# Rows of B by DRAM, next chunk's step sizes inside the gate products, and PSUM-resident norm and routing in a two-layer decoder

### What is the reference?

```python
# third block: experts, one chosen for each token
logits = x @ gate_w.T; sel = argmax(logits); out = experts[sel](x * sigmoid(max(logits)))
# fourth block: selective scan, 512 inner channels, 16 states, per batch of 1024 tokens
x_branch, z_branch = split(x @ in_proj_w.T)
x_conv = silu(causal_conv4(x_branch) + conv_b)
dt_lr, B_ssm, C_ssm = split(x_conv @ x_proj_w.T, [16, 32])
dt = softplus(dt_lr @ dt_proj_w.T + dt_proj_b)
def step(h, t):
    h = exp(dt[t] * A) * h + (dt[t] * x_conv[t]) * B_ssm[t]
    return h, einsum("dn,n->d", h, C_ssm[t])
y = (scan(step) + x_conv * D) * silu(z_branch) @ out_proj_w.T
# fifth block: 16-head attention on 77 context keys
# sixth block: silu(h w1) * (h w2) -> gelu(h1) -> gelu(h2) -> w3, width 1024
```

### What was edited?

VectorE calculates the next chunk's step sizes before the gate products of the present turn and their product with the input between the second and third of them, into PSUM banks 0 and 1. The rows of B go to DRAM with those of C and come back spread by DMA into SBUF; the spreads on TensorE, the three-part bf16 split of B and its ring of banks are gone. In a turn, state 5 (then state 6) is scanned before the first (second) half of the first softmax tile's work where it came after. The gelu of the second hidden layer's first half comes before the scaling of its second half. In the first stage, the norm after attention and the routing work in PSUM in place of SBUF copies, the epsilon is added on POOL, the last expert pair's norm of a turn comes before a part of the linear attention, and the experts' weights are asked for before the wait for the scattered rows.

```diff
+            def residual_ln_psum(self, dve, c, name, resid, k, dst):
+                ps = two(self.ring.filled(dve, c, name))
+                dve.tensor_tensor(ps, ps, resid[:], ALU.add)
+                dve.drain()
+                self.moments_dve(dve, ps, eps=False)
+                self.ring.free(self.apply_dve(dve, c, k, ps, dst), name)
...
+            bs = alloc(lb, "bs", [P, 2, 2, CH])
+            wdt = psum[:, 0:2, :].rearrange("p b (k n) -> p (b k) n", k=2)
...
                     for i in range(TT):
                         slot = q % PAIRS * TT + i
-                        row = sp.value_load(table[0:1, 0, slot:slot + 1], min_val=0, max_val=BATCH * REGION - P)
-                        sp.dma_start(xg[:, place(q), i, :], rows_dram[bass.ds(row, P), :]).then_inc(s_e_in[place(q)], 16)
                         e = sp.value_load(table[0:1, 1, slot:slot + 1], min_val=0, max_val=NE - 1)
                         sp.dma_start(we[:, place(q), i, :], t["e_W"][bass.ds(e, 1), :, :].rearrange("e p n -> (e p) n")
                                      ).then_inc(s_e_in[place(q)], 16)
+                    if q % PAIRS == 0:
+                        sp.wait_ge(s_sent, (q // PAIRS + 1) * CPB * TT * 16)
+                    for i in range(TT):
+                        slot = q % PAIRS * TT + i
+                        row = sp.value_load(table[0:1, 0, slot:slot + 1], min_val=0, max_val=BATCH * REGION - P)
+                        sp.dma_start(xg[:, place(q), i, :], rows_dram[bass.ds(row, P), :]).then_inc(s_e_in[place(q)], 16)
...
-                def c_spread(c, k):
-                    if k >= 2:
-                        SM["hc"].wait(sp, c, 2 * k - 2)
-                    elif not isinstance(c, int) or c:
-                        SM["hc"].wait(sp, c - 1, NST - 2 + 2 * k)
-                    pair_in(k)
+                def bc_spread(c, k):
+                    for used, dst, first, s in (("scanned", bs, 0, s_bs), ("hc", cs, NST, s_cs)):
+                        if k >= 2:
+                            SM[used].wait(sp, c, 2 * k - 2)
+                        elif not isinstance(c, int) or c:
+                            SM[used].wait(sp, c - 1, NST - 2 + 2 * k)
+                        pair_in(dst, first, k, s)
...
-                    X.residual_ln(dve, c, "ao", x_1, 1, x_2[:, :, 0:D])
+                    X.residual_ln_psum(dve, c, "ao", x_1, 1, x_2[:, :, 0:D])
...
-                def split_bc(c, ring, rc):
-                    ps = ring.filled(dve, rc, "xd")[:, 0:CH]
-                    dve.tensor_copy(xd_f[0:64, :], ps[0:64, :])
-                    dve.tensor_copy(xd_r[32:64, :], ps[32:64, :])
-                    dve.tensor_copy(xd_r[64:P, :], ps[64:P, :])
...
+                def rows_kept(c, ring, rc):
+                    ps = ring.filled(dve, rc, "xd")[0:XP, 0:CH]
+                    ring.free(dve.tensor_copy(xd_f[:], ps), "xd")
                     SM["xd"].by(dve.drain())
...
                 def states(c, ns):
                     for n in ns:
-                        name = f"B{n // 2}"
-                        row = two(b_ring.filled(dve, c, name))[:, n % 2, :]
-                        ins = dve.tensor_tensor(b_n, wdt[:], row.unsqueeze(1).to_broadcast([P, KI, CH]), ALU.mult)
-                        if n % 2:
-                            b_ring.free(ins, name)
+                        k = n // 2
+                        if n % 2 == 0:
+                            dve.wait_ge(s_bs[k % 2], (c * (NST // 4) + k // 2 + 1) * 16)
+                        dve.tensor_tensor(b_n, wdt, bs[:, k % 2, n % 2].unsqueeze(1).to_broadcast([P, KI, CH]), ALU.mult)
...
# VectorE, a turn
-                    if scan:
-                        step_sizes(it)
                     gate_y(c)
...
-                        states(it, range(3, 5))
+                        states(it, range(3, 6))
                     centre(c, 0)
                     if scan:
-                        states(it, range(5, 6))
+                        states(it, range(6, 7))
                     sums(c, 0)
                     if scan:
-                        states(it, range(6, 9))
+                        states(it, range(7, 9))
                     centre(c, 1)
...
                         mlp_norm(c - 1)
-                    up(c, range(NP))
+                    if nxt:
+                        step_sizes(it + 1)
+                    up(c, range(0, 2))
+                    if nxt:
+                        weighted()
+                    up(c, range(2, NP))
...
# ScalarE, a turn
                     if prev:
+                        gelus(c - 1, h0, [0])
                         scale_in(c, "d", h0, "v_s4", [2, 3])
-                        gelus(c - 1, h0)
+                        gelus(c - 1, h0, [1])
...
# TensorE, a turn (and in the passage)
-                    if scan:
-                        spread(it, [1])
...
# TensorE, first stage
-                    qkvg(it, 1, "k")
+                    qkvg(it, 1, "kg")
                     if late is not None:
...
-                    qkvg(it, 1, "gv")
+                    qkvg(it, 1, "v")
```

More of the change, by code:

```diff
@@ L53 @@
 INNER, NST, DTR, TAPS = 512, 16, 16, 4
+XP = DTR + 2 * NST
 KI = INNER // P
-BC = 2 * NST
-PARTS = 3
 ROW = D + 1
@@ L668, in decoder @@
             cs = alloc(lb, "cs", [P, 2, 2, CH])
-            dtr, c_rows = xd_f[0:DTR, :], xd_f[32 + NST:32 + 2 * NST, :]
+            dtr, bc_rows = xd_f[0:DTR, :], xd_f[DTR:XP, :]
+            wdt = psum[:, 0:2, :].rearrange("p b (k n) -> p (b k) n", k=2)
             b_n = psum[:, 2:4, :].rearrange("p b (k n) -> p (b k) n", k=2)
             softplus = xbuf[:, :, TAPS - 1:]
-            s_c, s_c_out, s_cs = sem("c_rows_landed"), sem("c_rows_out"), [sem(f"c_spread_{i}") for i in range(2)]
+            s_bc, s_bc_out = sem("b_c_rows_landed"), sem("b_c_rows_out")
+            s_bs, s_cs = ([sem(f"{r}_spread_{i}") for i in range(2)] for r in "bc")
             wb.update((n, alloc(lb, "sb_" + n, [P, *WB[n]])) for n in ("f_w1", "f_w2"))
@@ L684, in decoder @@
             pre_ring = make_ring("first", [("xd", "dve", 1), ("dt0", "act", 1), ("dt1", "act", 1), ("left out", None, 1)], 0, turns=1)
-            b_ring = make_ring("b", [(f"B{k}", "dve", 1) for k in range(NST // 2)], 0, 2)
             def body_ring(tag, base, turns, after, prev, states, nxt):
@@ L833, in _, with bc_first, pair_in @@
                             tiles_in(q + PLACES)
-                def c_first(c):
+                def bc_first(c):
                     if not isinstance(c, int) or c:
-                        for s in s_cs:
+                        for s in s_bs + s_cs:
                             sp.wait_ge(s, c * (NST // 4) * 16)
-                            sp.sem_inc(s_c_out, 1)
+                            sp.sem_inc(s_bc_out, 1)
                     SM["xd"].wait(sp, c, 1)
[L842 to L850, removed]
-                def c_spread(c, k):
-                    if k >= 2:
-                        SM["hc"].wait(sp, c, 2 * k - 2)
-                    elif not isinstance(c, int) or c:
-                        SM["hc"].wait(sp, c - 1, NST - 2 + 2 * k)
-                    pair_in(k)
+                    sp.dma_start(bc_dram[:, :], bc_rows).then_inc(s_bc, 16)
+                    sp.wait_ge(s_bc, c * 16 + 16)
+                    sp.sem_inc(s_bc_out, 1)
+                    bc_spread(c, 0)
+                def pair_in(dst, first, k, s):
+                    sp.dma_start(dst[:, k % 2].rearrange("p n t -> p (n t)"),
+                                 bc_dram[first + 2 * k:first + 2 * k + 2, :].rearrange("n t -> (n t)").unsqueeze(0).to_broadcast([P, 2 * CH])
+                                 ).then_inc(s[k % 2], 16)
+                def bc_spread(c, k):
[5 more added lines that the diff above has]
+                        pair_in(dst, first, k, s)
                 def store(c):
@@ L878, in turn @@
                         pos_in(it + 1)
-                    c_spread(it, 1)
-                    c_spread(it, 2)
+                    bc_spread(it, 1)
+                    bc_spread(it, 2)
                     if hidden:
@@ L883, in turn @@
                     for k in range(3, 7):
-                        c_spread(it, k)
+                        bc_spread(it, k)
                         if hidden:
@@ L890, in turn @@
                     load_kv(sp, b, s_kv_b)
-                    c_spread(it, NST // 2 - 1)
+                    bc_spread(it, NST // 2 - 1)
                     if hidden:
@@ L894, in turn @@
                     if nxt:
-                        c_first(it + 1)
+                        bc_first(it + 1)
                     if hidden:
@@ L906, in _ @@
                 pos_in(1)
-                c_first(0)
-                c_spread(0, 1)
+                bc_first(0)
+                bc_spread(0, 1)
                 for n in ("x1_Wq", "m_out", "x1_Wo", "f_w1", "f_w2"):
@@ L911, in _ @@
                 keep_pos(NCH - 1)
-                c_spread(0, 2)
+                bc_spread(0, 2)
```

(75 more changed lines are left out.)

56 lines of the change are left out of this document (18 added, 38 removed).

### What does the profiler show before the change?

The page is one execution under the profiler, slowest core; times in us unless marked ns, Lnnn a source line. Parts: engine busy times, 40 slices in busy tenths (PEclk is TensorE's granted clock), DMA queues, the critical chain, the costliest instruction groups (busy, mean ns, idle before and its releaser), DMA issues. The chain is left out here.

```text
span 1868.5 us, 24993 instructions
## 1 busy us (share of the span) xinstructions
PE 1572.0 (84%) x7536; PEld 1329.0 (71%) x7536; DVE 1173.9 (63%) x2167; ACT 841.1 (45%) x1694; POOL 855.0 (46%) x630
## 2 busy tenths in 40 slices
PE   6999999989898755545789989989989899789887
PEld 5888888877776644434677767877777678677776
DVE  3466466464645587789788787796887876752100
ACT  2343343333343443455655656566556555543221
POOL 1112112112122167478686686675875866841000
PEclk9999999999999977777899999999999999899999
DMA  6502202232200305313410101001001000000000
GB/s 249 218 6 62 65 3 62 65 94 70 58 19 19 92 23 147 106 41 108 137 29 21 28 22 26 22 18 30 22 20 31 25 21 24 18 15 1 1 6 6
DMA packets 72250, 95.08 MB, mean 51 GB/s; under 512 B 38572, under 2 KB 51936, under 8 KB 68976
## 3 DMA queue, kind: packets, MB, share of 16 engines
q1 hardware_dynamic: 69008, 78.39, 14.3%
q10 hardware_dynamic: 864, 9.47, 1.2%
q0 software_dynamic: 2304, 6.32, 1.2%
HBM read 66.03 MB, written 28.11 MB: 50 GB/s over the span
## 5 line engine op out<-in xcount | busy, mean ns | idle before, releaser
L295 PE MATMUL psum<-h,sb_f_h 128*128 128x256 f32 x2048 | 466.2, 388 | 37.0 <-DVE xmlp_p L399 23.9
L295 PEld LDWEIGHTS psum<-h,sb_f_h 128*128 128x128 f32 x2048 | 396.9, 195 | 98.0 <-DVE xmlp_p L399 23.9
L1092 POOL TENSOR_TENSOR hc<-hs,cs 128x1024 f32<-128x1024 f32 x128 | 301.3, 2354 | 162.6 <-DVE hs L1458 145.0
L1458 DVE TENSOR_TENSOR_SCAN hs<-hs,h_carry,psum 128x256 f32<-128x256 f32 x512 | 340.6, 728 | 30.5 <-ACT hs L1862 15.0
L1097 POOL TENSOR_TENSOR y<-y,hc 128x1024 f32<-128x1024 f32 x128 | 301.4, 2354 | 25.8 <-issue 25.8
L1862 ACT ACTIVATE hs<-dt,sb_v_alog 128x256 f32<-128x256 f32 x512 | 216.3, 497 | 19.1 <-POOL hc L1092 9.4
L1893 ACT ACTIVATE h<-psum,sb_v_s 128x256 f32<-128x256 f32 x128 | 53.5, 469 | 272.2 <-PE psum L295 272.1
L1451 DVE TENSOR_TENSOR psum<-wdt,psum 128x1024 f32<-128x1024 f32 x128 | 156.6, 1223 | 13.2 <-issue 2.7
L295 PE MATMUL psum<-xmlp_xT,sb_f_w 128*128 128x256 f32 x512 | 120.7, 399 | 9.3 <-ACTq L284 8.1
L295 PEld LDWEIGHTS psum<-xmlp_xT,sb_f_w 128*128 128x128 f32 x512 | 101.8, 201 | 27.0 <-ACT xmlp_xT L278 7.1
L427 POOL TENSOR_TENSOR xmoe_p<-xmoe_p,xmoe_rs 128x616 f32<-128x616 f32 x32 | 39.2, 1246 | 95.8 <-DVE xmoe_rs L409 95.8
(11 more groups left out here) (273 smaller groups left out, 2935.5 us busy)
## 6 DMA issues: line engine op xcount, KB each, us to landing
cs<-c_dram SPq DMA_DIRECT2D x64, 256.0 KB, 3.3
we<-in_e_W SPq DMA_DIRECT2D x32, 384.0 KB, 3.4
rows_dram<-we ACTq DMA_DIRECT2D x6, 1542.0 KB, 11.1
rows_dram<-we SPq DMA_DIRECT2D x8, 1156.5 KB, 7.8
sb_f_h<-in_f_h SPq DMA_DIRECT2D x16, 512.0 KB, 6.2
xg<-rows_dram SPq DMA_DIRECT2D x32, 128.5 KB, 2.8
rows_dram<-xo SPq DMA_DIRECT2D x32, 128.0 KB, 2.5
sb_f_w<-in_f_w SPq DMA_DIRECT2D x3, 1024.0 KB, 10.2
```

The source lines that it names most:

```text
L295: last = pe.matmul(ps[:, j * CH:(j + 1) * CH], w[:, k, m * P:(m + 1) * P], rhs[:, k, :], start=k == 0, stop=k == kt - 1)
L1092: SM["hc"].by(pool.tensor_tensor(out=hc[:], in0=hs[:, n % HS], in1=cs[:, k % 2, n % 2].unsqueeze(1).to_broadcast([P, KI, CH]), op=ALU.mult))
L1458: ins = dve.tensor_tensor_scan(h[:, j, :], h[:, j, :], b_n[:, j, :], h_carry[:, j, n:n + 1], ALU.mult, ALU.add)
```

### How fast was the old version?

| what | value |
|---|---|
| median of 3 runs | 1874.12 us (1871.67 to 1875.79) |
| profiled execution, its own time | 1870.3 us |
| profiled execution, span | 1868.5 us |
| mean granted TensorE clock | 0.938 |
| PE / PEld busy share | 84% / 71% |
| DVE / ACT / POOL busy share | 63% / 45% / 46% |
| 160 to 640 us (first stage): PE, DVE busy | 436.91, 267.40 us of 480 |
| 640 to 900 us (passage and turn 1's part): PE, DVE busy | 133.74, 211.33 us of 260 |
| 900 to 1430 us (turns): PE, DVE, POOL busy | 477.22, 409.92, 373.84 us of 530 |
| step sizes of L1442, four turns on end | 1175.5 to 1552.2 us, 125.6 us a turn |

### What did the forecast say?

TensorE, busy nine tenths of a second-stage turn, loses most where it meets VectorE's scan. 9.4 us a turn gives 56 us over six turns, three quarters taken: 42, plus perhaps 8 elsewhere: 1824 us, range 1798 to 1850.

### What happened to the run time?

New time over old: 0.9903, so faster.

| what | before | after |
|---|---|---|
| median | 1872.89 us (4 runs) | 1854.89 us (1852.45 to 1857.53, 4 runs) |
| ratio after to before | | 0.9903, 95% interval 0.9882 to 0.9923 |
| profiled execution, its own time / span | 1870.3 / 1868.5 us | 1854.11 / 1852.4 us |
| mean granted TensorE clock | 0.938 | 0.931 |
| a turn, mean of five from turn 2's head to turn 7's | 126.3 us | 126.3 us |

The kernel is 18 us faster, where about 50 had been forecast, and the turns, where 42 of them were to come from, took exactly as long as before. The turn length is read from the product of the scan's output with its gate, once a turn: 923.6 to 1554.9 us before and 915.3 to 1546.6 us after.

The account below looks back on a forecast made before the run.

Parts of the forecast that it names:

- the moved state: Second stage turn: one state scanned before the first centring, in VectorE's 3.88 us idle; second centring about 4 us sooner.
- POOL and ACT have room: Second stage turns: POOL and ACT can take the change; VectorE too, having more idle time than the 9.4 us.
- 9.4 had been counted: Sum for a turn: about 3 us of wait, 2.9 slow product, 1.5 gelu wait, 2 spreads; three quarters taken.
- The wait of 4.12 us and the slow product of 2.9 us: TensorE after the second pair of score tiles: about 3 us of the centring wait and 2.9 us of slow product saved.
- The divided gelu: Last product of a turn on TensorE: its 1.47 us wait for a gelu goes, counted as 1.5 us a turn.
- The spreads: TensorE spreading eight pairs of rows of B in a turn: 8 x 0.25 = 2 us saved a turn.
- The first stage: Put at zero: less VectorE work against a PSUM bank held longer and one more POOL instruction.
- The step sizes: 1.23 and 1.22 us of step sizes and weighting leave VectorE's turn head for its wait for gate products; no term.
- rows of B would seldom be waited for: B by DRAM: a pair of C took 3.3 us to land, against two states of some 4 us each to hide it.
- the passage: Stage between first and second: with turn 1 perhaps 8 us, from fewer VectorE copies and expert weights fetched earlier.
- The feared ending: B shares one in-order queue with C and expert tiles; 64 pairs late by 1 us each leave about 1885 us; slower 0.04.

### Why was the prediction wrong?

The direction was right and the size was not: 18 us came where 50 had been forecast, and the time, 1854.9 us, lay above a range that ended at 1850.

**The main cause: the moved state put POOL's scaling of the softmax on TensorE's path.** The prediction reckoned that one state scanned before the first centring (taking the largest score of a row off its scores), in 3.88 us of idle time of VectorE, would bring the second centring 4 us nearer at no cost, since "POOL and ACT have room". POOL has room over a turn, but none there. It runs two instructions of 2.35 us for each state against VectorE's some 4 us, in program order, and was busy without a break when the first tile's softmax sums were ready; its scaling stood behind one more state. TensorE waited 3.48 us for it and then ran its next eight products in 3.30 us, not 1.89, at a low clock. Putting that scaling ahead of one POOL product, with nothing else changed, took the kernel from 1854.9 to 1831.1 us and the wait to 1.16 us; putting the states back where they had been, on VectorE and POOL, gave 1835.1 us. Over five turns, TensorE's waits for the second centring (20.6 us) went and its waits for POOL's scaling grew from 14.6 to 36.6 us. So the move cost some 20 us as it was made, and would have won some 4 us with the scaling one place earlier. Even then a turn takes 122.8 us, 3.5 us less than before, where 9.4 had been counted and 7 were forecast after a discount; the next points say where the rest was lost. This is the step that failed, the claim that POOL had room: an engine's share of busy time was taken for slack at the one point that mattered.

**The wait of 4.12 us and the slow product of 2.9 us were counted as free to take; they were one end of a chain that stays as long as it was.** From VectorE's second centring to TensorE's transposes of that tile lie exponentials, a state, sums and the scaling: 1230.95 to 1242.84 us before, 1222.67 to 1235.06 us after, 12 us each. TensorE has one product of 7 us to put there. Before, it waited in front of that product (4.12 us) and ran it slowly; now it runs it at once and waits behind it (3.09 and 0.52 us), with low clock after that. Where the first scaling was put right, the second wait was 3.72 us, with 8.14 us for the product behind it. From the end of the second pair of score tiles to the product of the softmax with the values TensorE needed 23.6 us before, 21.7 in the changed kernel and 22.5 with the scaling put right. Of the 7 us that were counted, 1 to 2 were there to be had.

**The divided gelu removed its wait and won nothing in a turn.** It was put at 1.5 us in six turns. With the gelu undivided again a wait of 1.56 us was back, but the turns with a scan were no longer (125.9 against 126.3 us): the gate products behind it took 14.21 us, not 15.7, at a granted clock of 1.00, not 0.90. The wait had been taken for time to be saved, and the lower clock of the products behind it took the same time back. In turn 8, which has no scan and which the prediction did not look at, the division removes a wait of 3.35 us and turns a product of 10.06 us into one of 7.3: 5.7 us of the 18 measured. The rest of the 8.7 us gained from turn 8 on, 3 us, is the clock of the last two products, which varied between kernels whose end is the same.

**The spreads, put at 2 us a turn, were never tried alone.** In the kernel before, each of the eight pairs holds up TensorE's next product by some 0.22 us (1182.09 to 1182.31 us for one), which makes an estimate of 1.8 us a turn. With the states in their old places everything else in the turn brought 2.5 us together, against 3.5 counted for the spreads and the gelu.

**The first stage was put at zero and gave 7 to 10 us.** Its last routing came 6.6 us sooner, and with the old order around the last expert pair the kernel took 1864.5 us. The prediction weighed the norm in PSUM against one POOL instruction and passed over the reordering, though the diff shows it: a whole norm moves out from behind a piece of linear attention.

**The step sizes at the turn's end paid, at half their length.** The prediction described the move and gave it no term. With them back at the head the kernel took 1862.1 us: 7 us over six turns for 2.45 us of VectorE's work each.

**That rows of B would seldom be waited for was wrong as a statement and harmless in the turns.** VectorE waited 44.4 us for them over the whole kernel, 20.6 us of it in five turns, where the last pair queues behind 20 loads of keys and values that take 18 us to issue. With that pair asked for earlier, the wait went and the kernel did not gain (1858.4 us). In the passage two pairs came 5.7 and 8.1 us late; there, with turn 1, where 8 us had been forecast, the kernel gave back 2.1 us of its lead, and whether those pairs are the reason was not tried. The feared ending, 64 late pairs that cost what they are late, did not come.

### What carries over to other kernels?

When work moves ahead on one engine, move with it, or check, every in-order engine that follows: a short instruction that the busiest engine waits for belongs ahead of long ones that nobody waits for. A wait in front of a product is only worth its length if the chain that ends behind the product gets shorter too, and if the products that follow keep their clock; measure the chain from its first instruction to the last, not the gap. Busy shares of a turn tell nothing about a point in it, and the last turn, which lacks some of the work, has to be costed by itself.

### What did the runs show of the hardware?

Two instructions that each read SBUF slowed one another. VectorE's step sizes, two inputs from SBUF, took 1.23 us at the head of a turn with POOL idle and 2.13 us in their new place (median of the kernel 2.13 us), where POOL works. The timeline of POOL in the changed kernel beside that instruction (VectorE's ran from 1282.89 to 1285.02 us):

```profile
1281.58 2.35 POOL L1100 TENSOR_TENSOR hc<-hs,cs 128x1024 f32<-128x1024 f32 x1 [0.67 <-DVE hs L1457]
1284.10 3.14 POOL L1105 TENSOR_TENSOR y<-y,hc 128x1024 f32<-128x1024 f32 x1 [0.16 <-issue]
```

POOL's first instruction ends at 1283.93 us, which leaves VectorE 1.09 us of its 2.13; POOL's next takes 3.14 us instead of 2.36, and VectorE's ends 0.92 us into it. The Trainium skill, in "SBUF — State Buffer", section "Who interferes with whom", says that a VectorE instruction with two SBUF inputs contends with a GpSimd instruction that reads SBUF, and that the port pair the two engines share is an exclusive lock. The trace agrees in size: VectorE's instruction is longer by 0.90 us where POOL's still ran for 1.04, and POOL's by 0.78 us where VectorE's still ran for 0.92. With the step sizes back at the head of the turn, POOL idle, VectorE's took 1.23 us again.

TensorE's granted clock made short waits dearer than they look: after 3.5 us of idle time and ten transposes the next eight products took 3.30 us for 1.89, and after 3.35 us in turn 8 a product of 7.2 us took 10.06 us. The gate products, always behind a wait of 1.2 us, took 15.62 to 15.75 us in five turns of the changed kernel, 14.21 us in all five with a further wait of 1.56 us some 11 us earlier (the gelu undivided), and 14.21 to 17.10 us in the kernel before, which has that wait too. So a removed wait can come back as low clock, but the wait alone does not decide it; what else does was not found.
